# Two banks for attended rows, earlier loads of batch rows, and a last batch that is normalised, routed and sent in halves

**Profile.** One profiled execution on the slowest core, in us unless ns is written; L12 is line 12 of the kernel. 1 busy time (PEld: TensorE's weight loads), 2 busy tenths in 40 slices (PEclk: granted clock), 3 DMA queues, 4 the chain that ended last, 5 costly groups with the idle time before them and its releaser, 6 DMA issues.

```text
span 1004.1 us, 15482 instructions
## 1 busy us (share of the span) xinstructions
PE 729.4 (73%) x4732; PEld 476.2 (47%) x4732; DVE 544.9 (54%) x1974; ACT 373.6 (37%) x827; POOL 644.7 (64%) x592
## 2 busy tenths in 40 slices
PE   4599998897897978979978684200799998888200
PEld 2345554554553554545544442200688777676100
DVE  3566679778778777697687572610122222222028
ACT  2145654454454544545524341100354433333100
POOL 5115331786886885886876466777288888888630
PEclk9889998997998997999978776555799999999755
DMA  8694976356446545625445269200799999888977
GB/s 301 183 344 165 358 258 222 114 190 222 160 158 222 194 144 168 201 94 159 153 137 184 83 176 284 73 9 4 211 269 275 265 238 164 160 158 170 226 214 323
DMA packets 165133, 191.58 MB, mean 191 GB/s; under 512 B 21497, under 2 KB 146581, under 8 KB 165052
## 3 DMA queue, kind: packets, MB, share of 16 engines
q1 hardware_dynamic: 128636, 134.27, 42.0%
q0 software_dynamic: 30720, 38.03, 18.6%
q10 hardware_dynamic: 5696, 18.30, 5.0%
HBM read 100.77 MB, written 110.67 MB: 211 GB/s over the span
## 4 chain that ended last, share of the span: by engine, by line
PE 41%; DVE 15%; POOL 14%; issue 13%; DMA 12%; ACT 2%; SPq 1%; another core or an unknown queue 1%; POOLq 0%; DVEq 0%; ACTq 0%
DMA acc_d<-ys,xg 8%; POOL acc_d L725 6%; PE stageA L952 6%; POOL slots_d L642 6%; PE scores L980 5%; PE outT L1022 5%; PE scoresT L1002 4%; PE scoresT L1006 4%; PE scoresT L1181 4%; DVE junk L1249 3%; PE stageC L1059 2%; DVE pairs L1313 2%; PE stageA L962 2%; PE turns L1032 2%; PE stageC L1077 1%
## 5 line engine op out<-in xcount | busy, mean ns | idle before, releaser
L642 POOL DMA_INDIRECT slots_d<-H,dest x256 | 260.4, 1017 | 108.8 <-issue 63.7
L725 POOL DMA_INDIRECT acc_d<-ys,xg x128 | 198.4, 1550 | 63.1 <-ACT ys L886 31.4
L1249 DVE CUSTOM_DVE_ANT_0 junk<-scores,mask 128x256 bf16<-128x256 f32 x512 | 187.7, 419 | 91.0 <-PE scores L980 79.4
L779 ACT ACTIVATE PT<-scoresT 128x512 f32<-128x512 f32 (+1 forms) x320 | 153.2, 508 | 163.1 <-PE scoresT L1006 125.0
L1181 PE MATMUL scoresT<-xgT,wgu 128*128 128x256 f32 x512 | 129.4, 397 | 22.6 <-ACT xgT L873 21.8
L980 PE MATMUL scores<-Ks,Qs 96*128 96x256 bf16 x512 | 106.4, 292 | 37.2 <-DVE mrowmax L1249 26.9
L1002 PE MATMUL scoresT<-mask,identb 128*128 128x512 bf16 (+1 forms) x320 | 117.2, 366 | 18.8 <-DMA Qs<-MT 10.0
L1181 PEld LDWEIGHTS scoresT<-xgT,wgu 128*128 128x128 f32 x512 | 97.0, 196 | 49.2 <-ACT xgT L873 32.6
L1006 PE MATMUL scoresT<-Qs,Ks 98*128 98x256 bf16 (+1 forms) x640 | 117.9, 268 | 0.0
L1022 PE MATMUL outT<-PT,Va 128*32 128x256 f32 (+1 forms) x1280 | 95.0, 370 | 1.1 <-ACT PT L779 1.1
L596 POOL TENSOR_TENSOR r<-p,parts 128x512 f32<-128x512 f32 x32 | 39.3, 1227 | 75.7 <-ACT parts L771 74.2
(11 more groups left out here) (195 smaller groups left out, 1201.9 us busy)
## 6 DMA issues: line engine op xcount, KB each, us to landing
xg<-slots_d SPq DMA_DIRECT2D x64, 324.0 KB
slots_d<-blank ACTq DMA_DIRECT2D x26, 648.0 KB, 5.0
parts_d<-parts SPq DMA_DIRECT2D x32, 384.0 KB
Qs<-parts_d SPq DMA_DIRECT2D x96, 128.0 KB
Ks<-parts_d SPq DMA_DIRECT2D x90, 128.0 KB
acc_d<-zero SPq DMA_DIRECT2D x32, 272.0 KB
wgu<-L_ffn_w_gate_dram SPq DMA_DIRECT2D x64, 128.0 KB, 2.9
wgu<-L_ffn_w_up_dram SPq DMA_DIRECT2D x64, 128.0 KB, 2.9
```

Source lines behind the costliest of these rows:

```text
L642: pool.indirect_dma_start(out=slots_d[:, :], in_=H2[bt.par][:, t, :], in_offset=None, out_offset=bass.IndirectOffsetOnAxis(ap=dest[bt.par] ...
L725: pool.indirect_dma_start(out=acc_d[ACC[e]][:, :], in_=ys[e % NY][:, h, :], in_offset=None, out_offset=bass.IndirectOffsetOnAxis(ap=xg[e % ...
L779: sc_.activation(PT[m % NPT][:, :, 0:w], src, ACT.Exp).then_inc(sems["exp"], 1)
L1249: ins = v.tensor_tensor_reduce(out=junk[:, i, :], in0=bS[n % 2][:, i * 2 * P:(i + 1) * 2 * P], in1=mask[:, edge, :], scale=1.0, scalar=TAK ...
```

**Old kernel.**

| | before |
|---|---|
| median of 3 runs | 1005.35 us |
| profiled execution: time, span | 1005.8 us, 1004.1 us |
| mean granted clock of TensorE | 0.852 |
| busy share: TensorE, VectorE, ScalarE, GpSimd | 73%, 54%, 37%, 64% |
| chain that ended last: TensorE, VectorE, GpSimd, DMA | 41%, 15%, 14%, 12% |
| sends (L642) | 256, busy 260.4 us, mean 1017 ns |
| 604 to 655 us: TensorE, VectorE, GpSimd busy; clock | 16.32, 23.32, 36.81 us; 0.54 |
| 655 to 708 us: TensorE, VectorE, GpSimd busy; clock | 1.11, 1.84, 36.24 us; 0.50 |

**Computes.**

```python
h = _layernorm(x) * (1 + ca) + sa
x = x + ga * attn(h)                     # band of 64 keys to each side, 16 heads
h = _layernorm(x) * (1 + cb) + sb
scores = sigmoid(h @ gate_w.T)           # 64 experts; 4 of 8 groups, then the top 8
pos = running count of each expert, in the order of the rows
buf[e, pos] = h[row]                     # up to 256 rows for each expert
y = (silu(buf @ w_gate) * (buf @ w_up)) @ w_down
x = x + gb * sum over the 8 experts of weight * y
```

**Change tried.** The output product of the attended rows (`onT`, `op`) uses bank stageA beside stageC, both halves in one slot. The batch's input rows and modulation rows (`load_c`) are loaded in slot 13 of the batch's own attention, and the bias is added to them (`xb`) in slot 15, where both came with the next batch before. The steps done for batch 6 while batch 7 is attended have a table of their own (`LAST`); the sends of batch 5 then go two in each slot from 0 to 15, and eight of batch 6 go in slots 16 to 19. After attention, batch 7 is normalised, turned, routed and given places in two halves of 256 rows, and its product with the second gate moves from GpSimd to VectorE (into `xc`).

```diff
-    xb=(2,), onT=(2, 3), op=(4, 5), x1=(4, 5), x1_store=(10,), xs=(11,), stats2=(5, 5), c_rstd=(5,), xhat=(6,), norm2=(7, 7),
+    load_c=(13,), xb=(15,), onT=(2, 2), op=(3, 3), x1=(3, 4), x1_store=(10,), xs=(11,), stats2=(4, 5), c_rstd=(5,), xhat=(6,), norm2=(7, 7),
...
+LAST = dict(
+    load_c=(10,), xb=(13,), onT=(2, 2), op=(3, 3), x1=(3, 4), x1_store=(9,), xs=(8,), stats2=(4, 4), c_rstd=(4,), xhat=(5,), norm2=(6, 6),
+    h2T=(7, 7), lg=(8,), route=(8, 9, 9, 10, 10, 11, 11, 12, 13, 13, 14, 14), cnt=(14,), key=(15,), zero=(3,),
+)
...
+SEND_LAST = {SLOTS + slot: 2 for slot in range(16)}
+SEND_SELF = {slot: 2 for slot in range(16, 20)}
...
+HALVES = (slice(0, T // 2), slice(T // 2, T))
+        PAIR = (bC, bA)
+        LATE = dict(onT=(bA, bST[0]), op=(bST[1], bO), h2T=(bA, bST[0]), lg=(bC, bST[1]), cnt=(bT, bO))
...
-                    if slot == 0 and prev:
-                        load_c(prev)
+                    for _ in at("load_c", slot, now):
...
+                        load_c(now)
...
                 if mine:
-                    after(pool, "exp", now, 2 * slot + part)
+                    after(pool, "exp", now, 2 * slot + part - (2 if now.b == B - 1 else 0))
...
-                    for _ in at("xb", slot) if prev else []:
-                        c_xb(prev)
+                    for _ in at("xb", slot, now):
+                        c_xb(now)
...
+                    if not nxt:
+                        for i in range(SEND_SELF.get(slot, 0)):
+                            send(prev, sum(n for s, n in SEND_SELF.items() if s < slot) + i)
...
-            c_xb(last)
-            for i in range(10):
+            ready = sum(SEND_SELF.values())
+            for i in range(ready, ready + 6):
                 send(pre, i)
-            c_rstd(last)
-            c_xs(last)
-            for i in range(10, T * K):
+            c_rstd(last, HALVES[0])
+            send(pre, ready + 6)
+            c_rstd(last, HALVES[1], 4)
+            for i in range(ready + 7, T * K):
                 send(pre, i)
...
             def c_op(bt, n, bank=bC):
                 after(pe, "onT", bt, C)
-                if bank is bC:
-                    after(pe, "t1", bt, n)
...
-            c_norm(last, 0)
-            c_norm(last, 1)
-            for k in range(12):
-                c_route(last, k)
-            e_key(last, LATE["cnt"])
+            for half, ts in enumerate(HALVES):
+                c_norm(last, 0, ts, 2 * half)
+                c_norm(last, 1, ts, 2 * half)
+
+            v.tensor_tensor(xc[:], x1[:], mr[:, 3, :].unsqueeze(1).to_broadcast([P, T, D]), ALU.mult
+                            ).then_inc(sems["xs"], 1)
+            for half, ts in enumerate(HALVES):
+                for k in range(12):
+                    c_route(last, k, ts, HALF_PARTS, half)
+                e_key(last, LATE["cnt"][half], ts, half)
```

More of the change, by code:

```diff
@@ L95, in steps, with at @@
                 yield batch(b), k
-def at(name, slot):
-    return [k for k, s in enumerate(AT[name]) if s == slot]
+LAST = dict(
+    load_c=(10,), xb=(13,), onT=(2, 2), op=(3, 3), x1=(3, 4), x1_store=(9,), xs=(8,), stats2=(4, 4), c_rstd=(4,), xhat=(5,), norm2=(6, 6),
+    h2T=(7, 7), lg=(8,), route=(8, 9, 9, 10, 10, 11, 11, 12, 13, 13, 14, 14), cnt=(14,), key=(15,), zero=(3,),
+)
+def at(name, slot, now=None):
+    return [k for k, s in enumerate((LAST if now and now.b == B - 1 else AT)[name]) if s == slot]
 SEND = {20: 1, 21: 2, 22: 1, 23: 2, 24: 2, 25: 2, 26: 2, 27: 1, 28: 2, 29: 2, 30: 2, 31: 1, 32: 2, 33: 1, 34: 2,
@@ L108, with sends @@
 assert sum(SEND.values()) == T * K
-SENT_BEFORE = {slot: sum(n for s, n in SEND.items() if s < slot) for slot in SEND}
+SEND_LAST = {SLOTS + slot: 2 for slot in range(16)}
+SEND_SELF = {slot: 2 for slot in range(16, 20)}
+def sends(now, slot):
+    table = SEND if now.b < B - 1 else SEND_LAST
+    return sum(n for s, n in table.items() if s < SLOTS + slot), table.get(SLOTS + slot, 0)
 ROUTE_PARTS = [0, 3, 7, 11, 14, 17, 20, 23, 27, 31, 32, 36, 38]
+HALVES = (slice(0, T // 2), slice(T // 2, T))
+HALF_PARTS = [0, 3, 7, 11, 14, 17, 20, 23, 27, 27, 28, 32, 34]
 class Batch:
@@ L454, in body @@
                         store_mod()
-                    if now.b == 1 and slot == 0:
-                        sp.wait_ge(s_mod_st, 48)
-                    if slot == 0 and prev:
-                        load_c(prev)
+                    for _ in at("load_c", slot, now):
+                        if not prev:
+                            sp.wait_ge(s_mod_st, 48)
+                        load_c(now)
                     for bt, j in steps("store", now, slot):
@@ L464, in body @@
                         zero_acc(now)
-                    for _ in at("x1_store", slot) if prev else []:
+                    for _ in at("x1_store", slot, now) if prev else []:
                         store_x1(prev)
@@ L516, in _ @@
                 load_w(slice(n, n + 1), n)
-            store_x1(last)
+            store_x1(last, xc)
             for i in range(2):
@@ L620, in c_xs, with c_rstd @@
                                  ).then_inc(sems["xs"], 1)
-            def c_rstd(bt):
-                after(pool, "aggr2", bt, T)
+            def c_rstd(bt, ts=slice(0, T), done=0):
+                after(pool, "aggr2", bt, ts.stop)
                 after(pool, "xn2", bt, 0)
[L625 to L631, removed]
-            def send(bt, i):
-                if i == 0:
+                gp.tensor_scalar(ve2[:, ts], mv2[:, ts, 1], EPS, None, ALU.add).then_inc(sems["rstd2"], 1)
+                after(pool, "rstd2", bt, done + 1)
+                gp.tensor_tensor(rs2[:, ts], ve2[:, ts], half_c[:, ts], ALU.pow).then_inc(sems["rstd2"], 1)
+                gp.tensor_scalar(nmean2[:, ts], mv2[:, ts, 0], -1.0, None, ALU.mult).then_inc(sems["rstd2"], 1)
+                after(pool, "rstd2", bt, done + 3)
+                gp.tensor_tensor(nmean2[:, ts], nmean2[:, ts], rs2[:, ts], ALU.mult).then_inc(sems["rstd2"], 1)
+            def send(bt, i):
+                if bt.b == B - 1 and i % (T * K // 2) == 0:
+                    half = i // (T * K // 2)
+                    after(pool, "key", bt, 2 * half + 2)
+                    after(pool, "idc", bt, half + 1)
+                    after(pool, "route", bt, HALF_PARTS[-1] * (half + 1))
+                    after(pool, "h2", bt, 2 * half + 2)
+                elif i == 0:
                     pool.wait_ge(s_blank_st, 16 * BLANKS)
@@ L647, in send_some @@
             def send_some(bt, now, slot, part):
-                n = SEND.get(SLOTS + slot, 0)
+                first, n = sends(now, slot)
                 mine = range(0, n, 2) if part == 0 else range(1, n, 2)
                 if mine:
-                    after(pool, "exp", now, 2 * slot + part)
+                    after(pool, "exp", now, 2 * slot + part - (2 if now.b == B - 1 else 0))
                 for i in mine:
-                    send(bt, SENT_BEFORE[SLOTS + slot] + (i // 2 if part == 0 else (n + 1) // 2 + i // 2))
+                    send(bt, first + (i // 2 if part == 0 else (n + 1) // 2 + i // 2))
             def body(prev, now, nxt):
@@ L660, in body @@
                         a_rstd(bt)
-                    for _ in at("xb", slot) if prev else []:
-                        c_xb(prev)
-                    for _ in at("c_rstd", slot) if prev else []:
+                    for _ in at("xb", slot, now):
+                        c_xb(now)
+                    for _ in at("c_rstd", slot, now) if prev else []:
                         c_rstd(prev)
@@ L668, in body @@
                         a_split(bt, n)
-                    for _ in at("xs", slot) if prev else []:
+                    for _ in at("xs", slot, now) if prev else []:
                         c_xs(prev)
@@ L837, in body @@
                         a_p32(bt, j)
-                    for k in at("onT", slot) if prev else []:
-                        c_onT(prev, k)
-                    for _ in at("xhat", slot) if prev else []:
+                    for k in at("onT", slot, now) if prev else []:
+                        c_onT(prev, k, PAIR[k])
+                    for _ in at("xhat", slot, now) if prev else []:
                         c_xhat(prev)
-                    for k in at("h2T", slot) if prev else []:
-                        c_h2T(prev, k)
-                    for _ in at("lg", slot) if prev else []:
+                    for k in at("h2T", slot, now) if prev else []:
+                        c_h2T(prev, k, bC if nxt else PAIR[k])
+                    for _ in at("lg", slot, now) if prev else []:
                         c_ex(prev)
@@ L862, in _, with half_xhat, half_h2T, half_ex @@
                 c_onT(last, k, LATE["onT"][k])
[L863 to L866, removed]
+            def half_xhat(half):
+                after(act, "h2Tp", last, 0)
+                after(act, "rstd2", last, 4 * half + 4)
+                for t in range(T)[HALVES[half]]:
```

(158 more changed lines are left out.)

48 lines of the change are left out of this document (19 added, 29 removed).

**After the run.** Run time went up by 3.4%.

The changed kernel takes 1041.75 us (median of 10 runs, 1037.75 to 1048.68) where the kernel before takes 1006.27 us beside it: 1.0344 times the time, 95% interval 1.0309 to 1.0378.

A forecast was written before the change was run, and what follows sets the result against it. GpSimd, sending expert rows one by one after attention, was taken as the bound. Moved sends 10.2, wait and add 6.6, and small steps from 8.2 to 6.7 made 18 us; about 4 from the last batch made 22: 983 us, range 973 to 994.

The forecast's parts named there:

- the rival: Theory B, set up after the measurement: the two banks are the loss, by bunching work in one slot; no chance given.
- this wait: At slot 15, reached near 521.8 us, GpSimd would stand some 11 us until loads issued behind the stack loads land.
- most of this fits its idle time: In attention's batches, GpSimd's idle time was to absorb most of the some 11 us wait at slot 15; no idle figure.
- The case held for unlikely: 6 us of lag reaching ScalarE's norm and TensorE in six batches: about 1019 us; slower by over 0.2% had chance 0.06.
- 22 us off: Whole expected gain: 18 us from the stretch after attention and about 4 us from the last batch.
- the last batch was to give 4 us: Last batch: GpSimd idles 8.80 us for statistics, VectorE and TensorE stood too; earlier batch rows give back about 4 us.
- the stretch after attention was to give 18: GpSimd's sends after attention: 10.2 us of moved sends, 6.6 us of wait and add, small steps from 8.2 to 6.7.
- The add and its wait: After attention, between 604.9 and 611.44 us, GpSimd's wait and bias add on late batch rows go: 6.6 us.
- what stands between the sends: After attention: norm's small steps, a wait and the product moving to VectorE, 8.2 us, falling only to about 6.7.
- giving places in halves makes no new wait: After attention: first half's destinations ready near 638 us, GpSimd there near 642, so no new wait follows.
- Denser sends: Eight rows of batch 6 move into slots 16 to 19, ahead of attention's end: 8 x 1.28 = 10.2 us.

**Why the prediction was wrong.**

**The main cause.** The kernel became 35.5 us slower because GpSimd now stands about 12 us in every batch (22.8 and 19.9 us in the first two) in front of the bias add, waiting for rows that are loaded no earlier than before. With only this new place of load and add put into the kernel before, it took 1036.95 us beside 1009.87: 27.1 us. With add and residual sum back in their old slots, and all the rest of the change in place, it took 1015.74 beside 1007.46: 8.3 us are left. That the two banks are the main loss, the rival, does not hold: the kernel with two banks, with the halves after attention, and with the sends of the last batch spread as before, took 1013.41 us, 1.0057 times the time before.

**The step that failed.** The prediction saw this wait, and its size: the row loads are issued behind the twelve loads of keys and queries, so an add put into slot 15 comes about 11 us too early. It went wrong at "most of this fits its idle time", for which it gave no number. In three batches before the change GpSimd worked 166.8 of 215.3 us, but it waited for other engines only 21.0 us, 7.0 us in a batch; another 22.5 us are the 0.3 us between sends. A wait of 12 us where 7 us were idle makes the batch 5 us longer, and so it was: 71.8 to 77.3 us from add to add. GpSimd had followed the pace of attention, waiting 16.6 us in three batches for exponentials; after the change this is 4.1 us, and GpSimd sets the pace.

TensorE's granted clock over these three batches fell as well, from 0.91 to 0.86, and its busy time rose from 182.6 to 195.3 us. GpSimd's own account gives the longer batch without it; no run holds the clock still, so what the clock adds is not shown.

The case held for unlikely, 6 us of lag in each of six batches, was near the true one. Its time, 1019 us, was 23 us too low, but not for the lag: that was put at 36 us, and up to GpSimd's product for batch 5 (slot 11 of batch 6) the kernel lost 29.1 us. It was too low because it still took 22 us off. Of these, the last batch was to give 4 us and took 26.3, and the stretch after attention was to give 18 and gave 12.1.

**The harm goes on in the last batch.** It was to give back 4 us, since batch rows come earlier. From GpSimd's product for batch 5 to the end of attention it took 117.3 us instead of 91.0. GpSimd stands 12.2 us for its add once more, sends 15 times back to back, and ScalarE stands 10.75 us in that time; then GpSimd stands 14.19 us for statistics, where it stood 8.80 us before. With add and sum back this stretch took 102.8 us, and with the sends spread as before 93.7, in one profiled execution each.

**After attention: right in sign, a third too large.** 18 us were expected from there, 12.1 came. The add and its wait, 6.5 us, did go from that stretch. The term that was mis-sized is what stands between the sends, put at 8.2 us before and 6.7 us after. Before, it was 9.5 us: the last send is not the one at 700.28 us, as the prediction had it, but the next,

```profile
701.55 0.97 POOL L642 DMA_INDIRECT slots_d<-H,dest  x1 [0.30 <-issue]
```

and 63 steps of 1.28 us are 80.6 of the 90.1 us from 611.44 to it. After, it was 19.1 us: from the send at 661.78 to the last at 744.90 are 83.1 us and 50 steps, 64.0 us. Most of the rest is one wait of 13.92 us for statistics. The eight early sends and six more were already over 3.7 us after the end of attention (659.07 to 661.78 + 0.98), and GpSimd went on only 17.6 us after it, at 676.68; before, the statistics were complete 14.7 us after it (603.61 to 618.34). While GpSimd stood, 18 sends of batch 6 were ready, which the program puts behind the norm's steps; no run put them ahead. That giving places in halves makes no new wait did hold: after the norm's steps GpSimd sends without a wait to the last row.

**Denser sends: moved, not saved.** The changed last batch sends the rows of batch 5 two in each slot and eight rows of batch 6 ahead of attention's end. This was put at 10.2 us, and it took 10.0 us from the stretch after attention (97.9 us without it, 87.9 with it). But the time as a whole shows no gain: 1013.41 us with the sends spread over all 20 slots and none early, 1015.74 us with them dense, and in the profiles the stretch from GpSimd's product for batch 5 to the end of attention was 9.1 us longer with them. The halves and the early bias rows alone shortened the stretch after attention by 2.2 us (100.1 to 97.9): the add and its wait were gone, but GpSimd stood 8.67 us for statistics instead, for which it had not waited there before.

**What stays open.** Of the 6 to 8 us that remain without the early add, no run separates two banks from halves. With the add and sum back, ten executions of one kernel took 1007.88 to 1025.40 us, the slower ones at a lower granted clock; what sends an execution one way or the other is not shown. Nor is what ScalarE and VectorE wait for in the bursts of sends: such waits, which no recorded event ends, were 32 us in all before, 83 us after, and 60 us in the kernel before with only the new place of load and add.

**What to carry to other kernels.**

A new slot number is not an earlier load: look up what stands ahead of it in its queue's order, and what that waits for; here a load moved by a batch in the tables was issued in the same place, and its consumer alone moved. Before an in-order engine is given a wait, count its real idle time from its waits, without the gaps between its own DMA issues, and in the stretch where the wait will stand: GpSimd's busy share was 64% over the whole execution, but in these batches it had 7 us free in 72. And where work is pulled into a stretch that is itself on the path, compare both stretches, not only the one that got shorter.

**What the runs showed of the hardware.**

- A small copy waits with large ones on another queue: 8 KB issued by ScalarE at 383.21 us, between two SyncE loads of 512 KB at 382.82 and 383.31, released TensorE only at 391.32 us, after 6.99 us of standing. In the changed kernel, with these loads later, TensorE's four waits for that copy were 6.4 us together (254 to 486 us), here 25.9.
- While GpSimd sends rows back to back, ScalarE and VectorE stand for times that end in none of the recorded events ("remote"): 10.75 us of ScalarE in the burst that ended with the send at 584.15 us. Of VectorE's ten such waits in the changed kernel, five end within 0.13 us of one on ScalarE. They do not come with every burst: in the stretch after attention VectorE works on beside the sends from 683 to 710 us. The cause was not found.
